# Reordering all five instruction queues of an audio-tower block (attention and a top-2 mixture of experts) on eight cores

## The chip, the cores and the metric

One Trainium2 chip, all eight cores. Each core runs the same program on four of the 32 sequences, and no data passes between cores. The metric is the device time in microseconds (us) of the slowest core of one execution. The kernel before was run three times: 75.28, 75.88 and 76.59 us, so its median is 75.88 us. In the text PE is the tensor engine, DVE the vector engine, ACT the scalar engine, POOL GpSimd and SP the queue that issues most transfers.

## The reference, cut to what matters

```python
# tokens: 8 samples x 48 channels x 8 dims per patch, projected to 128; a marker token in front
z = einsum('btpc,ocp->bto', patches(x * chan_w + chan_b), conv_w) + sinusoidal(128, 128)
h = concatenate([marker, z], axis=1)                       # 32 x 129 x 128
# attention: 8 heads of 16, rotary on q and k, softmax over 129 keys
q, k, v = split(layernorm(h) @ qkv_w.T + qkv_b)
h = h + (softmax(rope(q) @ rope(k).T / 4) @ v) @ out_w.T + out_b
# mixture of 8 experts, the best two of each token
xf = layernorm(h); logits = xf @ Wg + bg
s, idx = top_k(logits, 2); w = softmax(s)
y_e = gelu(xf @ W1[e] + b1[e]) @ W2[e] + b2[e]              # for all eight experts
h = h + sum over the two chosen of w * y_e
```

## The kernel before, in words

A core holds four batches b = 0 to 3 of 128 patch tokens each, and their four marker tokens as a fifth small tile MT. All work is written out by hand: each engine has one straight list of calls to small helpers, and the order of that list is the order in which the engine runs them. An engine that waits for a semaphore holds back everything behind it in its list. No planner and no due times are in the program.

- **Fold.** The channel weights are folded into the patch projection: `conv_sb` arrives in eight pieces d. DVE builds columns j = 0 and 1 of `weff` (L636, L640), ACT makes the products of column j = 2 (`folded`, L517) and POOL adds them (L314), for `POOL_D` = 8 pieces. PE adds up the channel bias by products with a broadcast column (L1014, L1016). `keep_warm` (L1001) is a product of constants, 512 columns wide, whose result nobody reads: eight at the start, `FRONT_FILL` = 5, 2, 1, 1, 1 ahead of the first pieces, and 2 + 3 + 3 + 2 in the attention stage.
- **Tokens.** `embed(b)` (L1025, L1028) makes the tokens of a batch; DVE takes statistics (`first_stats`, `first_mean`, `first_eps`), POOL the inverse root (`first_root`, L296), DVE normalizes (`first_norm`, L625), PE transposes (`transposes(u)`, L1045) and projects (`project`, L1055; `project_v`, L1065) in three units: batch 0, batch 1, and batches 2 and 3 together. The marker has its own small chain (`marker_setup`).
- **Attention**, batch by batch: `scores(b)` (L1080) into the four PSUM banks 0 to 3; DVE takes the lowest values (`lows(b, n)`, L702, two halves); ACT the exponentials (`exps(b, n)`, L447, four heads each); PE transposes them (`transpose_probs(b, n)`, L1091); a copy brings them to SBUF (`take_pT(b, n)`, ACT L455 or DVE L711); `weigh(b)` (L1106, L1111) multiplies by the values; then `norm`, `transpose_att`, `take_attT`, `project_out` (L1122), `add_out`. `scores(b + 1)` waits until both halves of `exps(b)` are done, since it writes the same banks. ACT scales the keys for it (`pair`, L430) after POOL or DVE have added them (`add_keys`, L326). In the kernel before ACT does both halves of `take_pT` for batches 0 and 1, and half 0 of 2 and 3.
- **Experts**, in two groups g of two batches (the second with the marker tile): `transpose_x2(g)` (L1161), ACT copies it twice (`take_x2T`, L481 and L482), `gate_logits(g)` (L1171), on DVE the choice of two experts (`take_logits` to `split_gate`), `transpose_gates(g)`, and per expert n = 0 to 15 `hidden(n)` (L1186 to L1190, three products), `gelu` (ACT L499), `spread_gate(n)` (L1215), `give_gate(n)` (DVE L874) and `expert_out(n)` (L1234), which adds into a PSUM bank. `hidden(n)` waits for `gelu` n - 2, `spread_gate(n)` for `give_gate` n - 2. `add_y(g)` (L880) and the output transfer end a group.

SP issues `early`, four `conv` pieces, the marker, `following` (identity, positions, expert picks), `x` of batches 0 and 1, `wqkv`, `x` of batch 2, `main` (biases and tables), `x` of batch 3, then the later weights. ACT's queue issues the other four `conv` pieces.

## Time and profile before

| what | us |
|---|---|
| three runs, median | 75.28, 75.88, 76.59: 75.88 |
| the profiled execution, whole time | 75.57 |
| its slowest core (4), first to last instruction | 73.8 |
| its seven other cores | 71.4 to 72.2 |
| PE busy on core 4 | 66.2 (90%) |
| DVE, ACT, POOL busy on core 4 | 42.6, 36.8, 23.5 |

The profiled execution took 1.8 us more than its slowest core's span; that part lies outside the instructions. A row of a timeline gives start, duration, engine, line, what is written and read, the count of merged instructions, and in brackets the idle time just before with what ended it. Matmuls overlap by about 0.15 us in it, so that the work of PE is best read from start to start.

### The profile page before, as it was taken

Reading aid. Unit: us, or ns where it says so; the run is one execution under the profiler, and the core shown is the slowest. Engines: PE = TensorE matmul, PEld = TensorE weight load, DVE = VectorE, ACT = ScalarE, POOL = GpSimd, SP = SyncE. Lnnn points to the kernel's source line nnn. Section 1 sums busy time; section 2 is a strip of 40 time slices with the busy share of each in tenths; the row PEclk is TensorE's granted clock in tenths of the full one; section 3 lists DMA queues with packets and bytes.
Section 4 is the critical chain, followed back from the end, with each engine's and each line's share of the span. In section 5 each row is a group of like instructions: output and inputs, shape, how many; then the busy total and the mean of one; then the engine's idle time right before and its main releaser. Section 6 shows DMA issues by size and latency. Waiting matters only on the chain.

```text
span 73.8 us, 1500 instructions; the slowest of 8 cores (71.4 to 73.8 us)
## 1 busy us (share of the span) xinstructions
PE 66.2 (90%) x487; PEld 55.9 (76%) x490; DVE 42.6 (58%) x164; ACT 36.8 (50%) x108; POOL 23.5 (32%) x57
## 2 busy tenths in 40 slices
PE   5999689999899999999999999959976989999940
PEld 2338469999769678797697989849866969999930
DVE  0046389376999754153899678767649624243530
ACT  0574319055749999786467795152232035244000
POOL 6809077244459793683041200222100000000000
PEclk9999999999999999999999999999997589999998
DMA  0978999984000000000000000000000000200002
GB/s 4 291 131 256 266 245 305 312 310 169 24 4 4 0 0 0 13 0 0 0 0 0 0 0 0 9 0 0 0 0 0 4 0 0 71 9 0 0 0 72
DMA packets 3448, 4.61 MB, mean 63 GB/s; under 512 B 488, under 2 KB 3056, under 8 KB 3440
## 3 DMA queue, kind: packets, MB, share of 16 engines
q1 hardware_dynamic: 2864, 3.73, 16.7%
q10 hardware_dynamic: 576, 0.79, 4.1%
q8 instruction: 4, 0.07, 0.4%
q14 instruction: 4, 0.03, 0.1%
HBM read 4.25 MB, written 0.26 MB: 61 GB/s over the span
## 4 chain that ended last, share of the span: by engine, by line
PE 66%; DMA 12%; DVE 6%; ACT 6%; issue 4%; ACTq 2%; POOL 1%; DVEq 0%
PE banks L1234 12%; DMA conv_sb<-convw 12%; PE banks L1111 9%; PE banks L1091 4%; PE banks L1025 4%; PE banks L1186 4%; PE banks L1014 3%; PE banks L1215 3%; ACT probs L447 3%; PE banks L1190 3%; PE banks L1187 3%; PE banks L1080 3%; PE banks L1001 2%; PE banks L1122 2%; PE banks L1106 2%
## 5 line engine op out<-in xcount | busy, mean ns | idle before, releaser
L1234 PE MATMUL banks<-w_sb,hid 128*128 128x128 f32 x80 | 12.5, 293 | 0.9 <-DVE hid L874 0.9
L1234 PEld LDWEIGHTS banks<-w_sb,hid 128*128 128x128 f32 x80 | 11.0, 203 | 1.2 <-DVE hid L874 1.1
L296 POOL TENSOR_TENSOR rstd<-var_eps,power 128x1 f32<-128x1 f32 (+1 forms) x10 | 5.7, 571 | 17.3 <-DVE var_eps L783 12.5
L874 DVE TENSOR_TENSOR hid<-banks,hid 128x256 f32<-128x256 f32 (+1 forms) x16 | 6.7, 424 | 7.4 <-PE banks L1215 7.4
L447 ACT ACTIVATE probs<-banks,low 128x129 f32<-128x129 f32 x32 | 8.8, 382 | 2.3 <-DVE low L702 2.3
L1001 PE MATMUL banks<-const-bfloat16-1.0 128*128 128x512 bf16 x25 | 8.9, 477 | 1.0 <-PEq L1377 0.8
L499 ACT ACTIVATE hid<-banks,main_sb 128x256 f32<-128x256 f32 (+1 forms) x16 | 7.3, 473 | 4.5 <-PE banks L1190 4.5
L1111 PEld LDWEIGHTS banks<-v,probsT 128*128 128x128 f32 x64 | 7.5, 192 | 0.0
L1111 PE MATMUL banks<-v,probsT 128*128 128x17 f32 x64 | 7.4, 258 | 0.0
L1186 PE MATMUL banks<-x2T_hi,w_hi 128*128 128x256 f32 (+1 forms) x16 | 6.2, 386 | 1.2 <-ACT hid L499 1.2
L702 DVE TENSOR_REDUCE low<-banks 128x4 f32<-128x516 f32 x8 | 5.3, 689 | 3.1 <-PE banks L1080 3.1
L1014 PEld LDWEIGHTS banks<-conv_sb,early_sb 128*128 128x128 f32 x42 | 5.5, 190 | 1.9 <-DMA conv_sb<-convw 1.6
L640 DVE SCALAR_TENSOR_TENSOR weff<-conv_sb,early_sb,weff 128x128 f32<-128x128 f32 x14 | 4.9, 399 | 3.2 <-DMA conv_sb<-convw 3.2
L1014 PE MATMUL banks<-conv_sb,early_sb 128*128 128x128 f32 x42 | 5.9, 279 | 1.0 <-DMA conv_sb<-convw 1.0
L1001 PEld LDWEIGHTS banks<-const-bfloat16-1.0 128*128 128x128 bf16 x28 | 3.2, 123 | 4.1 <-issue 3.5
L1215 PE MATMUL banks<-gateT,spread 128*128 128x256 f32 (+1 forms) x16 | 5.4, 334 | 0.1
L517 ACT ACTIVATE folded<-conv_sb,early_sb 128x128 f32<-128x128 f32 x8 | 2.9, 394 | 4.1 <-DMA conv_sb<-convw 4.1
L1190 PE MATMUL banks<-x2T_lo,w_hi 128*128 128x256 f32 (+1 forms) x16 | 4.8, 300 | 0.0
L1187 PE MATMUL banks<-x2T_hi,w_lo 128*128 128x256 f32 (+1 forms) x16 | 4.8, 298 | 0.0
L1186 PEld LDWEIGHTS banks<-x2T_hi,w_hi 128*128 128x128 f32 x16 | 3.3, 208 | 1.9 <-ACT hid L499 1.6
L1055 PE MATMUL banks<-xnT,wqkv_sb 128*128 128x128 f32 (+1 forms) x24 | 4.5, 316 | 0.2 <-DVE rope_b L679 0.2
L1091 PE MATMUL banks<-following_sb,probs 128*128 128x128 f32 x32 | 4.6, 274 | 0.0
(144 smaller groups left out, 129.4 us busy)
## 6 DMA issues: line engine op xcount, KB each, us to landing
w_sb<-w SPq DMA_DIRECT2D x2, 512.0 KB, 9.4
conv_sb<-convw ACTq DMA_DIRECT2D x4, 192.0 KB, 5.7
conv_sb<-convw SPq DMA_DIRECT2D x4, 192.0 KB, 7.6
x_sb<-xt SPq DMA_DIRECT2D x4, 192.0 KB, 8.8
wqkv_sb<-wqkv SPq DMA_DIRECT2D x1, 320.0 KB, 8.3
out<-h SPq DMA_DIRECT2D x2, 128.0 KB
main_sb<-main SPq DMA_DIRECT2D x1, 215.5 KB, 9.0
following_sb<-following SPq DMA_DIRECT2D x1, 132.0 KB, 8.3
```

The costliest lines, as they stand in the source:

```text
L447: ins = nc.scalar.activation(probs[:, s, i, :], bank(i // 2)[:, (i % 2) * KEYS:(i % 2 + 1) * KEYS], ACT.Exp, bias=low[:, s, i:i + 1], scal ...
L499: nc.scalar.activation(hid[:, n % HID_BUFS, 0:cols], bank(HID_BANK[n % 2])[:, 0:cols], ACT.Gelu, bias=const("b1")[:, e:e + 1]).then_inc(ge ...
L874: v.tensor_tensor(hid[:, n % HID_BUFS, 0:cols], bank(SHARE_BANK[n % 2])[:, 0:cols], hid[:, n % HID_BUFS, 0:cols], ALU.mult).then_inc(gated, 1)
L1001: mm(bank(n), one_bf16.to_broadcast([P, P]), one_bf16.to_broadcast([P, 512]), start=True, stop=True)
L1014: mm(bank(4)[:, 0:HID], c.to_broadcast([P, P]), conv_sb[:, d, j, :], start=(j == 0 and d == 0), stop=False)
L1091: ins = nc.tensor.transpose(bank(PT_BANK[n])[:, i * P:(i + 1) * P], probs[:, b % 2, n * HALF + i, 0:TOKENS], ident)
L1111: ins = mm(bank(PV_BANK[b])[:, i * VH:(i + 1) * VH], probsT[:, s, i, :], v1[:, b, i, :], start=False, stop=(i == HEADS - 1), skip_group_ch ...
L1186: mm(dst, w1_hi[:, e, :], x2T_hi[:, cols], start=True, stop=False)
L1187: mm(dst, w1_lo[:, e, :], x2T_hi[:, cols], start=False, stop=False)
L1190: mm(dst, w1_hi[:, e, :], x2T_lo[:, cols], start=False, stop=True).then_inc(hid_ready, 1)
L1215: mm(bank(SHARE_BANK[n % 2])[:, 0:cols], spread[:, e, :], gateT[:, g, 0:cols], start=True, stop=True).then_inc(share_ready, 1)
L1234: ins = mm(bank(Y_BANK[g])[:, c], hid[:, n % HID_BUFS, c], w2_sb[:, e, :], start=False, stop=(e == EXPERTS - 1), skip_group_check=True)
```

## The change

- The lists of PE, DVE, ACT and POOL are written in a new order, down to single calls; the expert loop is unrolled. On PE the marker's transposition comes after `embed(2)`, `embed(3)` after the projections of batch 0, `scores(3)` right after the second `transpose_att`; `hidden(7)` to `hidden(9)` stand around `gate_logits(1)`, and `expert_out` 11 to 15 stand at the end in a row.
- `take_pT(0, 1)` and `take_pT(1, 1)` go from ACT to DVE.
- `POOL_D` is 7: the last addition of column j = 2 of `weff` is a fused multiply and add on DVE.
- `FRONT_FILL` is 5, 0, 0, 0, ...: five constant products fewer; in the attention stage there are 6 in place of 10.
- `x` of batch 0 is issued ahead of `following`.
- Some helpers are cut in two (`take_x2T` into `round_x2T` and `take_x2T`, which now waits for the first; `norm`, `marker_max`, `marker_heads`, `split_gate`), with a semaphore wait between the parts.
- Waits move with the calls: `embed(3)` waits for `setup_taken`, `project_out(0)` for `wo_in`.

```diff
-POOL_D = 8
+POOL_D = 7
-FRONT_FILL = (5, 2, 1, 1, 1, 0, 0, 0)
+FRONT_FILL = (5, 0, 0, 0, 0, 0, 0, 0)
...
+            sp.dma_start(x_sb[:, 0], xt[0]).then_inc(x_in[0], 16)
             sp.dma_start(following_sb[:, :], following).then_inc(following_in, 16)
-            for b in range(2):
-                sp.dma_start(x_sb[:, b], xt[b]).then_inc(x_in[b], 16)
+            sp.dma_start(x_sb[:, 1], xt[1]).then_inc(x_in[1], 16)
...
# POOL, the new list (it was: roots 0 to 3, marker bias, bias 0, keys 1, queries 1, bias 1, v 0 and 1, ...)
+            marker_root()
             first_root(0)
+            add_marker_out_bias()
+            add_out_bias(0)
             first_root(1)
             first_root(2)
+            add_out_bias(1)
+            copy_v(0)
+            split_w1(0)
+            split_w1(1)
             first_root(3)
+            split_w1(2)
+            split_w1(3)
+            split_w1(4)
+            add_out_bias(2)
+            split_w1(5)
+            copy_v(1)
+            add_out_bias(3)
+            copy_v(2)
+            copy_v(3)
             add_keys(1)
             add_queries(1)
             add_keys(2)
             add_keys(3)
             weigh_marker(0)
+            add_queries(2)
+            add_queries(3)
...
# ACT
+            def take_x2T(g):
+                act.wait_ge(x2T_rounded, g + 1)
...
             take_v(1)
             take_xnT(2)
+            exps(0, 0)
+            take_v(2)
+            exps(0, 1)
             pair(1, 0)
             pair(1, 1)
             take_pT(0, 0)
-            take_pT(0, 1)
...
# DVE
+            for d in range(POOL_D, PER_CHAN):
+                dve.wait_ge(weff_pool, d - 1)
+                at = POOL_J * PER_CHAN + d
+                v.scalar_tensor_tensor(out=weff[:, POOL_J, :], in0=conv_sb[:, d, POOL_J, :],
+                                       scalar=const("cw")[:, at:at + 1], in1=weff[:, POOL_J, :],
+                                       op0=ALU.mult, op1=ALU.add).then_inc(weff_pool, 1)
...
+            marker_variance()
+            add_positions()
             first_stats(0)
...
             add_out(0)
...
             lows(3, 0)
+            add_out(1)
...
# PE, attention
+            pe.wait_ge(pT_taken[0], 1)
+            keep_warm(PT_BANK[0], 2)
             weigh(0)
+            keep_warm(PT_BANK[1], 1)
...
             scores(2)
+            pe.wait_ge(taken["q"], 3)
+            keep_warm(PV_BANK[1], 1)
+            transpose_att(0)
+            keep_warm(PV_BANK[1], 1)
             weigh(1)
-            keep_warm(PT_BANK[1], 3)
+            keep_warm(PT_BANK[1], 1)
             transpose_probs(2, 0)
+            project_out(0)
+            transpose_att(1)
+            scores(3)
+            project_out(1)
+            transpose_probs(2, 1)
+            marker_scores()
+            transpose_probs(3, 0)
             weigh(2)
             marker_transpose()
+            transpose_probs(3, 1)
             transpose_x2(0)
             marker_values()
             transpose_att(2)
             gate_logits(0)
             hidden(0)
+            project_out(2)
...
# PE, experts (it was: expert_out(n), hidden(n + 4), spread_gate(n + 2) for each n)
+            spread_gate(4)
+            expert_out(2)
+            spread_gate(5)
+            transpose_x2(1)
+            spread_gate(6)
+            expert_out(3)
+            spread_gate(7)
+            hidden(7)
+            gate_logits(1)
+            hidden(8)
+            hidden(9)
+            expert_out(4)
+            hidden(10)
...
+            expert_out(6)
+            expert_out(7)
+            transpose_gates(1)
+            hidden(13)
+            hidden(14)
...
+            expert_out(11)
+            expert_out(12)
+            expert_out(13)
+            expert_out(14)
+            expert_out(15)
```

## Rows read from the trace of the kernel before

**Rows 1.** The page: span, busy time, granted clock in 40 slices

```profile
span 73.8 us, 1500 instructions; the slowest of 8 cores (71.4 to 73.8 us)
PE 66.2 (90%) x487; PEld 55.9 (76%) x490; DVE 42.6 (58%) x164; ACT 36.8 (50%) x108; POOL 23.5 (32%) x57
PEclk9999999999999999999999999999997589999998
```

**Rows 2.** The view of all cores: span and mean granted TensorE clock

```profile
core 1: 72.2 us, clock 1.000
...
core 3: 71.9 us, clock 1.000
core 4: 73.8 us, clock 0.973
```

**Rows 3.** Timeline of PE on core 4, experts: start, us, instruction, [idle before, releaser]

```profile
48.11 0.27 PE L1118 MATMUL banks<-following_sb,att 128*128 128x128 f32 x1
49.21 0.39 PE L1186 MATMUL banks<-x2T_hi,w_hi 128*128 128x256 f32 x1 [0.82 <-ACT hid L499]
...
53.73 0.74 PE L1171 MATMUL banks<-main_sb,x2T 128*4 128x8 f32 x6 [0.18 <-ACT x2T L482]
...
56.07 1.14 PE L1234 MATMUL banks<-w_sb,hid 128*128 128x128 f32 x4 [0.94 <-DVE hid L874]
...
61.01 0.39 PE L1186 MATMUL banks<-x2T_hi,w_hi 128*128 128x260 f32 x1 [0.38 <-ACT hid L499]
```

**Rows 4.** The same view on core 3, whose clock stays up

```profile
55.63 0.71 PE L1234 MATMUL banks<-w_sb,hid 128*128 128x128 f32 x4 [0.94 <-DVE hid L874]
...
59.04 0.39 PE L1186 MATMUL banks<-x2T_hi,w_hi 128*128 128x260 f32 x1 [0.27 <-ACT hid L499]
```

**Rows 5.** Timeline of DVE on core 4 around 55 us

```profile
54.50 0.17 DVE L801 TENSOR_TENSOR logits<-banks,main_sb 128x16 f32<-128x16 f32 x1 [1.58 <-PE banks L1171]
...
55.61 0.41 DVE L874 TENSOR_TENSOR hid<-banks,hid 128x256 f32<-128x256 f32 x1
```

**Rows 6.** The chain that ended last, core 4: start, us, what

```profile
23.16 2.08 ACT probs L447 x8
...
28.87 0.66 PE banks L1001 x3
...
35.88 0.65 PE banks L1080 x8
```

**Rows 7.** Timeline of PE on core 4: fold, scores(0), gate_logits(0)

```profile
10.82 2.27 PE L1014 MATMUL banks<-conv_sb,early_sb 128*128 128x128 f32 x18 [0.35 <-DMA conv_sb<-convw]
...
21.28 0.72 PE L1080 MATMUL banks<-k_pair,q_all 32*128 32x258 f32 x8
...
42.88 0.51 PE L1171 MATMUL banks<-main_sb,x2T 128*128 128x8 f32 x4
```

**Rows 8.** Instructions on x_sb: issue of batch 2, and all times to landing

```profile
L271 SPq DMA_DIRECT2D x_sb<-xt x1: 707/707/707, 6.3 to 6.3; - x1
...
DMA to landing us min/median/max: 8.3/8.8/9.2
```

**Rows 9.** Timeline of ACT and DVE on core 4: the copies of transposed probabilities

```profile
25.28 1.29 ACT L455 COPY probsT<-banks 128x512 f32<-128x512 f32 x2
34.86 0.69 DVE L711 COPY probsT<-banks 128x512 f32<-128x512 f32 x1 [1.11 <-PE banks L1091]
```

**Rows 10.** Timeline of ACT on core 4: the two copies of the second group

```profile
53.02 0.38 ACT L481 CAST x2T_hi<-banks 128x260 fp32r<-128x260 f32 x1 [2.68 <-PE banks L1161]
53.29 0.38 ACT L482 COPY x2T<-banks 128x260 f32<-128x260 f32 x1
```

**Rows 11.** Timeline of POOL on core 4: additions beside DVE and alone

```profile
11.28 2.10 POOL L314 TENSOR_TENSOR weff<-weff,folded 128x128 f32<-128x128 f32 x3 [0.35 <-ACT folded L517]
...
21.72 0.46 POOL L326 TENSOR_TENSOR k_all<-rope_a,rope_b 128x128 f32<-128x128 f32 x1 [0.75 <-DVE rope_b L679]
...
31.67 1.69 POOL L362 TENSOR_TENSOR w_lo<-w_sb,w_hi 128x128 fp32r<-128x128 f32 x4 [0.71 <-ACT w_hi L475]
```

More of the change, by code:

```diff
@@ L581, in _ @@
             take_gateT(0)
+            gelu(0, 3)
             take_attT(3)
-            for e in range(3, EXPERTS):
-                gelu(0, e)
-                if e == 5:
-                    take_x2T(1)
-                if e == 6:
-                    tanh(1)
+            gelu(0, 4)
+            gelu(0, 5)
+            gelu(0, 6)
+            round_x2T(1)
+            take_x2T(1)
+            gelu(0, 7)
+            gelu(1, 0)
+            gelu(1, 1)
+            tanh(1)
+            gelu(1, 2)
+            gelu(1, 3)
+            gelu(1, 4)
             take_gateT(1)
-            for e in range(EXPERTS):
-                gelu(1, e)
+            gelu(1, 5)
+            gelu(1, 6)
+            gelu(1, 7)
         @block.vector
@@ L897, in _ @@
             first_eps(2)
+            first_norm(1)
+            take("q", 0)
+            take("k", 0)
+            add_keys(0)
+            add_queries(0)
             first_stats(3)
             first_mean(3)
+            first_eps(3)
+            take("k", 1)
             first_norm(2)
-            take("k", 0)
-            first_eps(3)
-            add_keys(0)
-            take("q", 0)
             first_norm(3)
-            add_queries(0)
-            take("k", 1)
-            take("q", 1)
@@ new lines, in _ @@
+            give_gate(5)
+            give_gate(6)
+            split_x2T(1)
+            give_gate(7)
+            take_logits(1)
+            sorted_at1 = sort_logits(1)
+            best_gap(1, sorted_at1)
+            places_at1 = best_places(1)
+            names_at1 = best_names(1, places_at1)
+            shares_at1 = shares(1)
+            picked_at1 = pick_best(1, names_at1)
+            given_at1 = give_shares(1, shares_at1, picked_at1)
+            add_shares(1, given_at1)
+            rounded_at1 = round_gate(1)
@@ L992, in _ @@
+            split_gate(1, rounded_at1)
+            add_y(0)
+            give_gate(8)
+            give_gate(9)
+            give_gate(10)
+            give_gate(11)
+            give_gate(12)
+            give_gate(13)
+            give_gate(14)
+            give_gate(15)
             add_y(1)
```

362 lines of the change are left out of this document (179 added, 183 removed).

## The prediction

> **What bounds the kernel now.** I read the page first. PE is busy 90% of a span of 73.8 us, the other engines 58% and less, and the clock row drops in slices 31 to 33 [rows 1]. The view of all cores says where that comes from: core 4 has a mean clock of 0.973 and is the slowest, cores 1 and 3 show 1.000 and end 1.6 and 1.9 us earlier [rows 2]. The same work on both kinds of core, from the first product of `expert_out(4)` to `hidden` of the next stage, takes 61.01 - 56.07 = 4.94 us on core 4 and 59.04 - 55.63 = 3.41 on core 3 [rows 3, 4]. So the low stretch (1.2 GHz, half of the full 2.4) costs 1.53. It comes right behind the thinnest part of PE's list: between 48 and 61 us PE waits 0.82, 0.18, 0.94 and 0.38, in all 2.32 us [rows 3]. From start to start it is more: 1.10 lie between the first two rows, where such a transposition alone takes 0.11, so that wait is 0.99; the durations overlap by 0.1 to 0.15 at each wait, and the four come to about 2.8.
>
> Why these waits? The 0.94 is told by DVE: it takes the logits at 54.50 and goes through the choice of experts, and the `give_gate` for which PE waits starts only at 55.61 behind it [rows 5]. The 0.82 and 0.38 are `hidden` waiting for `gelu`, each time after ACT had been held by a copy earlier in its list. PE's list has work that was ready in all four places (the `hidden` of later experts, `start_y`), but behind the wait. In the attention stage the chain runs through PE and through the exponentials (2.08 us for eight) and holds constant products, 0.66 for three [rows 6].
>
> The sum goes against the profiled execution, 75.57 us, which is 0.31 under the median of 75.88. 75.57 - 73.8 = 1.8 lie outside the span and stay.
>
> **The change part by part.** PE is the path nearly everywhere, so I laid out its new list with the durations of the rows and asked at each wait whether what it waits for is ready.
>
> *Front.* Five constant products fall away. PE waits for the `conv` pieces afterwards anyway (0.35 before 10.82 [rows 7]), so they cost and give 0. `POOL_D` = 7: POOL's last three additions take 2.10 beside DVE, 0.7 each [rows 11]; the last is replaced by a DVE instruction that waits for the sixth. One such addition leaves POOL, one instruction of about 0.35 joins DVE, and both stay under PE's bias products, which run until 13.1 [rows 7]: 0. On SP `x` of batch 0 passes `following`, a place each; both were there before PE got through: 0. The marker's statistics now stand between the fold and `add_positions` on DVE, some 0.65; they make the end of `embed(0)` late by at most 0.1, and the marker's transposition, 0.15, no longer stands ahead of it. `embed(2)` is now reached at about 15.2, and its data, issued at 6.3 with up to 9.2 to landing, are there at 15.5 [rows 8]: +0.3. `embed(3)` comes late enough never to wait for its own. ACT copies the transposed first batch sooner. I get `scores(0)` at 20.9, against 21.28 [rows 7]: -0.4.
>
> *Attention.* ACT loses two copies of 0.5 to 0.6 each and DVE gains two of 0.6 to 0.7 [rows 9]; DVE has room there, and the copy lies beside the second half of the exponentials. But POOL now does six `split_w1`, two biases and three copies, some 3.5 us from 21.2, before `add_keys(1)`, and ACT scales these keys after `exps(0)`, 0.7. By my layout `add_keys(1)` ends at 24.9, `scores(1)` can start at 25.75, where PE's own work ends at 25.7: just in time, no gain. `scores(2)` gains 0.4, and `scores(3)` stands right after the second `transpose_att`, at 34.1 against 35.88 [rows 6], so its exponentials start 1.7 earlier. Most of it is given back: `marker_scores` waits for `add_out(1)`, which stands behind `lows(3, 0)` on DVE (PE waits 0.35, and `transpose_probs(3, 0)` and `weigh(2)` are queued behind). `gate_logits(0)` comes at 41.3 instead of 42.88 [rows 7], of which 0.9 is the constant products. Ten of these become six: 4 x 0.22 [rows 6] = 0.88, bounded by 0 if PE waits for exponentials in their place. I take -0.6, since in two of the four places the exponentials are within 0.2 us of PE. All else in front and attention together, the -0.4 above included: -0.5; the ends are -1.0 (the start of `scores(3)` partly kept) and +2.0 (the third rival).
>
> *Experts.* Here the order counts. `hidden` 8 and 9 stand behind `gate_logits(1)`, `hidden` 10 to 12 between `expert_out` 4 to 6, so that PE has over 3 us of ready work while DVE chooses the experts. `hidden(5)` stands behind two `expert_out`, long after its `gelu`. Each of the four waits of [rows 3] then has other work in its place. Against this, the second copy of `take_x2T` has to wait for the first: it starts 0.27 after it now and could start at 0.38 at the earliest [rows 10], twice +0.1, hidden behind `hidden(7)` in group 1. DVE gives the gates one by one ahead of the choice; what is late next is `spread_gate(4)`, which needs `give_gate(2)` behind `add_out(3)` and its statistics. Of the 2.8 I leave 0.7 (one wait like the 0.82, less a bit): -2.1. Ends: -2.8 and -1.0.
>
> *Clock.* With the waits gone the stretch has no cause left that the trace shows: -1.53. Ends: -1.53 and 0.
>
> Sum: -0.6 - 0.5 - 2.1 - 1.5 = -4.7, so **70.8 us**.
>
> One rule speaks against the first part of POOL's list. First the row: an addition on POOL takes 0.7 beside DVE's fused multiply and add, which read two tiles of SBUF, 0.46 beside the rotary ones, which read PSUM, and 0.42 with DVE idle (1.69 / 4) [rows 11]. The Trainium skill ("SBUF — State Buffer", section "SBUF: two separate sides") says why: VectorE and GpSimd share one pair of ports, taken for a whole instruction, and an instruction of VectorE with two SBUF inputs blocks one of GpSimd that reads SBUF. What VectorE does between 21.2 and 24.9 reads PSUM but for one normalization, so by that rule too POOL's additions stay near 0.43; if the slow row held for them, eight would come 8 x 0.27 = 2.2 us later.
>
> **The rivals.**
> 1. *The clock falls once somewhere, on some core.* The execution counts its slowest core, and eight cores have eight chances. For: there are fewer constant products, and `weigh` is thin work for PE. Against: the thinnest stretch is gone, and in the attention stage of before no core fell. +1.53: 72.4.
> 2. *The waits of the expert stage only move.* DVE and ACT hold their own new lists, and one call late holds the rest. Then only the constant products and some tenths are gained, and the clock falls as before: 75.57 - 1.1 = 74.5; with part of the waits regained, 73.8 to 75.5.
> 3. *Keys come late.* POOL's eleven calls ahead of `add_keys(1)` run at the 0.7 of the slow row; `scores(1)`, `weigh(0)` (its marker product is queued behind the keys) and all behind it slip by 2.2: 73.0.
> 4. *Slower: the clock stays low in the front.* From 6 to 29 us nine of the 28 constant products are gone. If core after core worked at 1.2 GHz there, each stretch would cost about 1.5 as in [rows 3, 4]; from the forecast it takes five, all on one core, to pass 77.4: 70.8 + 7.6 = 78.4. With one to three the kernel is still faster or the same. Against: PE still has all its real products there, and no core fell there before.
> 5. *The change does not do what it says*: the lists are plain code, so the order is certain; I give this nothing.
>
> **How the numbers follow.** Forecast 0.50 (69.4 to 71.8), rival 1 0.21, rival 3 0.12, rival 2 0.12, rival 4 0.05. Two per cent of 75.88 is 1.5, about what a measurement of this kernel tells from no change: faster is below 74.4, slower above 77.4. Faster: 0.50 + 0.21 + 0.12 and a third of rival 2, 0.87. Same: the rest of rival 2, 0.08. Slower 0.05. The range has the best ends of the terms below, -0.9 - 1.0 - 2.8 - 1.5 = -6.2, so 69.4, and takes in rivals 1 and 3 above, up to 73.2; it leaves out rival 2, rival 4 and the tails.
>
> **What would show it.** Right: all cores at a clock of 1.000 within the span; PE without a wait over 0.4 us behind 45 us; the last `expert_out` issued at 65 to 66 us on the slowest core; `scores(3)` near 34. Wrong: a wait of PE before `scores(1)` put down to POOL or `pair` (rival 3); a granted clock under 1 on any core, in the front (rival 4) or later (rival 1); waits of PE on `hid` from DVE or ACT of a sum over 1.5 us (rival 2).

## The result and the profile after

The kernel after takes 0.932 times the time of the kernel before (95% interval 0.922 to 0.943), about 5.1 us less of 75.8. Its four executions took 70.66, 80.85, 70.34 and 83.62 us, median 75.75; in the second and the fourth, two cores of one die ran at a mean clock of 0.77 to 0.83 and ended at 76.6 to 81.8 us, the comparison leaves these two out, and as no trace of them was kept, it stays open where they lost it. The profiled execution is the first, 70.66 us.

The page of after, its slowest core, as [rows 1] of before:

```profile
span 68.8 us, 1485 instructions; the slowest of 8 cores (66.7 to 68.8 us)
PE 61.7 (90%) x481; PEld 53.1 (77%) x481; DVE 44.0 (64%) x167; ACT 36.2 (53%) x105; POOL 22.6 (33%) x56
PEclk9999999999999999999999999999999999999999
```

The share of PE is 90% as before, in a span that is 5.0 shorter: 4.5 us of PE's busy time are gone with it. DVE has 1.4 more, about the two copies of 0.7, ACT 0.6 less. The clock row has no dip. The view of all cores (span, mean granted clock), as [rows 2]:

```profile
core 1: 67.6 us, clock 1.000
core 2: 68.8 us, clock 1.000
```

Core 2 is the slowest now, at full clock. The median core went from 71.9 to 67.6, -4.3. The slowest went from 73.8 to 68.8, -5.0: it stood 1.9 above the median core in before, by the clock, and stands 1.2 above it in after, by something else.

Where the time went is read from the starts of the same pieces of work on PE: each `scores(b)`, `gate_logits(0)`, and the end of the last product of `expert_out`. Medians of the eight cores; behind `scores(0)` the cores of one kernel agree within 0.03 us unless one of them has a low stretch (three single exceptions, of 0.05, 0.1 and 0.2 up to `scores(1)`), so a tenth counts in such a table though the spans scatter by one us and more:

| us | `scores(0)` starts | to `scores(1)` | to `scores(2)` | to `scores(3)` | to `gate_logits(0)` | to the last product's end |
|---|---|---|---|---|---|---|
| before | 20.92 | 4.60 | 4.46 | 5.46 | 7.08 | 26.60 |
| after | 20.36 | 5.45 | 4.34 | 4.21 | 7.14 | 23.32 |
| difference | -0.56 | +0.85 | -0.12 | -1.25 | +0.06 | -3.28 |

In all -4.3: 0.56 ahead of `scores(0)`, 0.46 in the attention stage, 3.28 behind `gate_logits(0)`. But two calls stand on the other side of a cut in the new list. `transposes(2)` stood ahead of `scores(0)` (0.31 us from its start to the next, core 3 of before) and stands behind it; `hidden(0)` stood ahead of `gate_logits(0)` (0.47) and stands behind it. Counted with the same calls in each part, the front gained 0.25, the attention stage 0.30 and the expert stage 3.75. Inside the attention stage `transpose_probs(2, 1)` and `project_out(1)` have moved behind `scores(3)`, so a part of its -1.25 is moved work as well. The gain of the expert stage is seen at once in busy time by stretch: from, to, length, then busy us and instructions of PE, PEld, DVE, ACT and POOL, granted clock, DMA share, GB/s. First after, core 2, a part of the attention stage and one of the expert stage:

```profile
21.00:43.00 22.00, 20.73 (x176) 17.44 (x174) 16.89 (x48) 17.30 (x55) 10.04 (x25) 1.00 0.01 2
...
48.00:61.00 13.00, 13.00 (x111) 12.53 (x110) 9.28 (x44) 6.87 (x18) 1.10 (x2) 1.00 0.04 12
```

And before, core 4, the stretch that has the four waits of [rows 3]:

```profile
47.00:61.00 14.00, 11.59 (x77) 10.15 (x76) 8.55 (x43) 4.21 (x13) 1.22 (x3) 0.88 0.01 2
```

Before got 77 matmul records through in 14 us with 2.4 us idle, partly at half the clock; after gets 111 through in 13 us with no idle time. PE of after, core 2, at the second choice of experts, the place of the 0.94 wait:

```profile
53.02 0.74 PE L1252 MATMUL banks<-main_sb,x2T 128*4 128x8 f32 x6
53.61 0.37 PE L1267 MATMUL banks<-x2T_hi,w_hi 128*128 128x260 f32 x1
53.82 0.28 PE L1268 MATMUL banks<-x2T_hi,w_lo 128*128 128x260 f32 x1
...
54.05 0.28 PE L1267 MATMUL banks<-x2T_hi,w_hi 128*128 128x260 f32 x1
54.17 0.28 PE L1268 MATMUL banks<-x2T_hi,w_lo 128*128 128x260 f32 x1
...
54.41 0.61 PE L1315 MATMUL banks<-w_sb,hid 128*128 128x128 f32 x4
...
57.44 0.48 PE L1281 MATMUL banks<-following_sb,gate_parts 4*16 4x4 f32 x3
```

The logits (L1252) start at 53.02, 0.7 sooner than in [rows 3], and `hidden(8)`, `hidden(9)` (both L1267) and `expert_out(4)` (L1315) run while DVE chooses. The rows show a smaller gain too: the first product of `hidden` takes 0.21 us to the next start behind another kind of product (53.61), and 0.12 behind another `hidden` (54.05). Over the expert stage its 16 first products take 3.2 us in before (core 3), where most `hidden` stand alone, and 2.6 in after (core 6), where half of them come behind another `hidden` or `spread_gate`. Why, no run shows. On DVE the choice lasts from 54.04 to the last split of the gates:

```profile
54.04 0.16 DVE L858 TENSOR_TENSOR logits<-banks,main_sb 128x16 f32<-128x16 f32 x1
...
56.52 0.18 DVE L925 TENSOR_TENSOR gate_parts<-gate,gate_parts 128x24 f32<-128x24 f32 x1
```

That is 2.66 us, and PE comes for its result only at 57.44. From 43 us on no row of PE on core 2 has idle time in brackets. The 22 us of attention still have 1.3 us without PE. The waits that are left, core 2, PE:

```profile
19.04 0.33 PE L1124 MATMUL banks<-following_sb,xn 128*128 128x128 f32 x1 [0.57 <-DVE xn L658]
...
22.84 0.44 PE L1124 MATMUL banks<-following_sb,xn 128*128 128x128 f32 x2 [0.59 <-DVE xn L658]
23.74 0.71 PE L1144 MATMUL banks<-wqkv_sb,xnT 128*128 128x128 f32 x4 [0.46 <-ACT xnT L425]
...
37.35 1.13 PE L1211 MATMUL banks<-k_all,qm_pad 128*128 128x129 f32 x8 [0.22 <-DVE h L777]
```

The first three are `transposes(1)`, `transposes(2)` and `project_v(2)`; the last is `marker_scores`. Behind the first two stands POOL's list, core 2:

```profile
17.33 0.40 POOL L374 TENSOR_TENSOR h<-h,main_sb 4x128 f32<-4x128 f32 x1 [2.37 <-DMA main_sb<-main]
...
18.07 1.05 POOL L296 TENSOR_TENSOR rstd<-var_eps,power 128x1 f32<-128x1 f32 x2
...
20.49 0.87 POOL L359 TENSOR_TENSOR w_lo<-w_sb,w_hi 128x128 fp32r<-128x128 f32 x2 [0.24 <-ACT w_hi L485]
21.32 0.55 POOL L296 TENSOR_TENSOR rstd<-var_eps,power 128x1 f32<-128x1 f32 x1
21.83 1.28 POOL L359 TENSOR_TENSOR w_lo<-w_sb,w_hi 128x128 fp32r<-128x128 f32 x3
```

Two things stand here. `first_root(3)` (L296 at 21.32) is queued behind two `split_w1`; `transposes(2)` needs it. And `first_root(1)` (L296 at 18.07) is queued behind `add_marker_out_bias` and `add_out_bias(0)`, which need `main`. In the old list the roots had nothing of `main` ahead of them. On core 2 `main` lands late, and the chain that ended last goes through it:

```profile
6.75 10.45 DMA main_sb<-main
17.70 0.40 POOL h L338
18.10 0.52 POOL rstd L296
18.64 0.36 DVE xn L658
```

On cores 0 and 5 the same addition (L374) starts at 15.47 and 14.87, on core 2 at 17.33. That is what holds core 2 behind its neighbours in this execution, and nothing in the prediction spoke of it.

### The profile page after: what moved, and what is told of

Read it like the earlier page. It is cut to its first block, busy times and chain, and to the rows that moved or that the text cites. A ratio compares the mean times of both kernels' runs of the same rounds, so it can differ in the third digit from the quotient of the medians.

```text
span 68.8 us, 1485 instructions; the slowest of 8 cores (66.7 to 68.8 us)
## 1 busy us (share of the span) xinstructions
PE 61.7 (90%) x481; PEld 53.1 (77%) x481; DVE 44.0 (64%) x167; ACT 36.2 (53%) x105; POOL 22.6 (33%) x56
## 2 busy tenths in 40 slices
DMA packets 3448, 4.61 MB, mean 67 GB/s; under 512 B 488, under 2 KB 3056, under 8 KB 3440
## 4 chain that ended last, share of the span: by engine, by line
PE 61%; DMA 15%; SPq 8%; POOL 4%; DVE 3%; issue 3%; ACT 2%; DVEq 0%; POOLq 0%
DMA main_sb<-main 15%; PE banks L1315 13%; PE banks L1190 10%; PE banks L1170 5%; PE banks L1267 3%; PE banks L1159 3%; PE banks L1296 3%; PE banks L1271 3%; PE banks L1268 3%; PE banks L1134 3%; SPq L264 2%; PE banks L1078 2%; DVE xn L658 2%; PE banks L1211 2%; PE banks L1305 2%
## 5 line engine op out<-in xcount | busy, mean ns | idle before, releaser
L1315 PE MATMUL banks<-w_sb,hid 128*128 128x128 f32 x80 | 10.5, 275 | 0.0
L1315 PEld LDWEIGHTS banks<-w_sb,hid 128*128 128x128 f32 x80 | 9.8, 191 | 0.0
L296 POOL TENSOR_TENSOR rstd<-var_eps,power 128x1 f32<-128x1 f32 (+1 forms) x10 | 5.5, 551 | 12.9 <-DVE var_eps L840 10.6
L1078 PE MATMUL banks<-const-bfloat16-1.0 128*128 128x512 bf16 x19 | 7.0, 502 | 0.8 <-PEq L1490 0.8
L1078 PEld LDWEIGHTS banks<-const-bfloat16-1.0 128*128 128x128 bf16 x19 | 2.3, 131 | 4.3 <-issue 3.5
L1267 PE MATMUL banks<-x2T_hi,w_hi 128*128 128x256 f32 (+1 forms) x16 | 5.3, 329 | 0.0
L1296 PE MATMUL banks<-gateT,spread 128*128 128x256 f32 (+1 forms) x16 | 4.4, 324 | 0.0
L1170 PEld LDWEIGHTS banks<-following_sb,probs 128*128 128x128 f32 x32 | 3.7, 141 | 0.4
```

The lines of the kernel that those rows point to most:

```text
L1078: mm(bank(n), one_bf16.to_broadcast([P, P]), one_bf16.to_broadcast([P, 512]), start=True, stop=True)
L1170: ins = nc.tensor.transpose(bank(PT_BANK[n])[:, i * P:(i + 1) * P], probs[:, b % 2, n * HALF + i, 0:TOKENS], ident)
L1267: mm(dst, w1_hi[:, e, :], x2T_hi[:, cols], start=True, stop=False)
L1296: mm(bank(SHARE_BANK[n % 2])[:, 0:cols], spread[:, e, :], gateT[:, g, 0:cols], start=True, stop=True).then_inc(share_ready, 1)
L1315: ins = mm(bank(Y_BANK[g])[:, c], hid[:, n % HID_BUFS, c], w2_sb[:, e, :], start=False, stop=(e == EXPERTS - 1), skip_group_check=True)
```

## The experiments

The theory after this comparison: (a) the new list of the expert stage gives about 3.3 us by itself; (b) the low stretch of before is caused by the thin part of PE's list ahead of `expert_out(4)`; (c) of the front and attention, only the four constant products gain, and POOL's new list gives part of it back. The rivals: the two halves need each other; the clock falls for another reason; POOL's list costs nothing since PE bounds.

"Median core" below is the median span of the cores that had their clock, over all executions of a kernel: 71.9 for before (71.8 in one group of runs), 67.6 for after. "Fell" counts cores with a mean clock of 0.91 to 0.98, of those that are left when cores below 0.91 are taken out; one low stretch gives 0.975 and about 1.4 us (73.2 against 71.8). In the runs of before taken beside the experiments 61 of 216 cores fell, and its medians are 75.11 to 75.46. The profiled execution of each kernel, cut as in the table above:

| us | `scores(0)` | to (1) | to (2) | to (3) | to the gates | to the end |
|---|---|---|---|---|---|---|
| before | 20.92 | 4.60 | 4.46 | 5.46 | 7.08 | 26.60 |
| expert stage alone | 20.75 | 4.61 | 4.45 | 5.47 | 7.47 | 23.44 |
| front and attention alone | 20.00 | 5.45 | 4.34 | 4.22 | 7.79 | 27.07 |
| gap filled | 20.96 | 4.60 | 4.45 | 5.47 | 7.07 | 26.58 |
| before, nine products fewer | 21.01 | 4.60 | 4.34 | 5.39 | 7.08 | 26.60 |
| after | 20.36 | 5.45 | 4.34 | 4.21 | 7.14 | 23.32 |
| after, front's five back | 20.17 | 5.46 | 4.34 | 4.21 | 7.15 | 23.31 |
| after, all nine back | 20.74 | 5.46 | 4.64 | 4.65 | 7.14 | 23.31 |
| roots first | 20.52 | 5.75 | 4.34 | 4.21 | 7.14 | 23.32 |
| copies on ACT | 20.12 | 5.46 | 4.34 | 4.21 | 7.15 | 23.32 |
| keys first | 20.11 | 5.26 | 4.34 | 4.21 | 7.15 | 23.31 |
| roots and keys | 20.05 | 5.27 | 4.58 | 4.21 | 7.15 | 23.31 |
| roots, keys, copies | 20.16 | 5.27 | 4.59 | 4.21 | 7.15 | 23.32 |
| no products in attention (the four cores that kept the clock) | 19.96 | 5.45 | 4.35 | 3.87 | 7.14 | 23.31 |

The first column scatters by a few tenths from execution to execution with the landing of the transfers; the others don't. Mind the cut at the gates: `hidden(0)` stands ahead of `gate_logits(0)` in the four kernels with the old expert stage (26.58 to 27.07 in the last column) and behind it in the others.

**The expert stage alone**: before, with the lists of after from the end of the attention stage on (PE from `marker_values` on), and the cut helpers that they need.

```diff
 # ACT
-            take_x2T(0)
-            nc.scalar.activation(warm_act[:, :], one, ACT.Gelu)
+            nc.scalar.activation(warm_act[:, :], one, ACT.Gelu)
+            round_x2T(0)
+            take_x2T(0)
...
 # PE and DVE in the same way, to the end of the lists
```

> The kernel before up to marker_values, with the new order of the expert stage behind it on PE, ACT and DVE. Theory: the gain lies mostly there. From gate_logits(0) to the last product the changed kernel takes 23.0 us on the median core, the one before 26.3: spans of undisturbed cores near 72.0 - 3.3 = 68.7, no core below a clock of 0.99 within its span, time about 70.6 to 71.2. Rival (the new front and attention stage are what makes the new expert stage fit): PE waits again between 48 and 61 us, spans near 70.5 or more, time above 72.5.

Measured: median core 68.9, so -3.0. The executions took 72.83, 75.49, 75.43, 75.45 and 83.56 us, and no ratio is given for them. Their length is the clock's: 7 of the 36 cores left fell. Core 7, PE, then its windows:

```profile
43.30 0.61 PE L1205 MATMUL banks<-main_sb,x2T 128*128 128x8 f32 x4 [0.66 <-ACT x2T L485]
```

```profile
40.00:44.00 4.00, 3.28 (x28) 2.89 (x26) 2.20 (x8) 3.46 (x8) 0.42 (x1) 0.98 0.00 0
44.00:47.00 3.00, 3.00 (x13) 2.35 (x13) 2.28 (x20) 0.95 (x3) 0.00 (x0) 0.50 0.00 0
```

With the old list ahead of it PE waits 0.66 for `x2T` before `gate_logits(0)` (7.47 in the table where after has 7.14), since `hidden(0)`, which filled this place in before, now comes behind. Behind that wait the granted clock is 0.50, 1.2 GHz, on two of the eight cores of this execution: 13 matmul records in 3 us. So the new list of the expert stage gives 3.2 behind `gate_logits(0)` by itself (23.44 against 26.60) and loses 0.4 ahead of it, and what is left, 2.8, is more than the 2.1 of the prediction's sum.

**The front and attention alone**: after, with the lists of before from the same points on.

```diff
 # lists of after up to here; from here those of before (PE from marker_values() on)
-            hidden(7)
-            gate_logits(1)
-            hidden(8)
-            hidden(9)
-            expert_out(4)
+                expert_out(n)          # in the loop of before, each followed by
+                hidden(n + 4)          # hidden(n + 4) and spread_gate(n + 2)
```

> The other half: the changed kernel up to marker_values, with the old order of the expert stage. Theory: the front and the attention stage bring 1.0 us at gate_logits(0) on the median core (42.5 to 41.5), the old expert stage keeps its waits and, on some core, its stretch at the low clock: spans near 71.0, the slowest one 72 to 72.8, time 74.0 to 74.8. If the two halves add up, this gain and that of the late half come to the 4.3 us of the median core. Rival (the halves help only together): no gain here, 75.5.

Measured: median core 71.6, -0.3; times 77.7, 75.53, 82.68, 87.54 and no ratio; 10 of the 28 cores left fell. The old waits are back, here on core 0:

```profile
48.48 0.39 PE L1252 MATMUL banks<-x2T_hi,w_hi 128*128 128x256 f32 x1 [0.82 <-ACT hid L512]
...
55.46 0.71 PE L1300 MATMUL banks<-w_sb,hid 128*128 128x128 f32 x4 [0.93 <-DVE hid L927]
```

They are the 0.82 and 0.94 of [rows 3] to a hundredth. The halves give 3.0 and 0.3 by the median core, and both together 4.3, so 1.0 comes only when they are joined. From `scores(0)` to the end, without the scatter of the first column, it is 1.65: -2.76 with the expert stage alone, +0.67 with front and attention alone, -3.74 with both. So the rival was right in part. The rows say where this lies. The expert stage alone loses its 0.66 wait for `x2T` (0.96 from `transpose_att(2)` to `gate_logits(0)`, where before has 0.11). Front and attention alone loses 27.07 - 26.60 = 0.47 behind `gate_logits(0)`; of the 7.79 up to it, 0.65 more than in after, all is `hidden(0)`, which takes 0.68 here (40.99 to 41.67 on core 0) where it took 0.47 in before. That these losses come from lists of DVE and ACT that were made for a later `scores(3)` is argued and not shown; which call of them it is was not tried.

**The gap filled**: before, with four constant products in the place of the 0.94 wait.

```diff
+                if n == 4:
+                    keep_warm(GATE_BANK[1], 4)
                 expert_out(n)
```

> The kernel before with four more constant products ahead of expert_out(4), where PE waits 0.94 us; nothing else moves. Theory (the clock falls because that stretch is thin): no core falls to 1.2 GHz before its last product, the slowest core loses the 1.5 us, the median core keeps its 72.0, time 74.0 to 74.4. Rival (the fall has another cause, or is chance of that one core): one core or more again at a mean clock of 0.97, time 75.5 as before.

Measured: 74.46, 74.24, 73.75 and 74.37 us, ratio 0.983 (0.976 to 0.990). The median core is unchanged (71.75), and 0 of 32 cores fell. PE on core 3:

```profile
54.39 1.05 PE L1001 MATMUL banks<-const-bfloat16-1.0 128*128 128x512 bf16 x4
55.48 0.71 PE L1234 MATMUL banks<-w_sb,hid 128*128 128x128 f32 x4
```

The products fill the wait and nothing else, `expert_out(4)` starts at 55.48 where it started at 55.63 in [rows 4]. So the clock term is a term by itself and can be had without any reordering, for one line. The wait alone does not decide: all eight cores of before have it, and 155 of the 216 cores above kept the clock. Its size in the metric is 1.7% of 75.5, 1.3 us, and not 1.53: when the stretch is gone the next slowest core counts, 72.0 to 72.7 here, not the median one.

**Nine constant products out of before**: five in the front, four in the attention stage.

```diff
-FRONT_FILL = (5, 2, 1, 1, 1, 0, 0, 0)
+FRONT_FILL = (5, 0, 0, 0, 0, 0, 0, 0)
...
-            keep_warm(PT_BANK[1], 3)      # behind weigh(0), and again behind weigh(1)
+            keep_warm(PT_BANK[1], 1)
```

> The kernel before with the five constant products of the front and four of the attention stage (two after each of weigh(0) and weigh(1)) left out. Theory: the front ones are worth 0, the other four 0.6 us together (0.88 less what PE then waits for exponentials), spans near 71.4 on undisturbed cores, time about 75.0, with the low stretch of 56 us still there. Rival (the fills hold the clock): cores fall to 1.2 GHz in the front or the attention stage, each stretch costing about 1.5 us, time 76 to 78.

Measured: median core 71.8 against 71.9, a gain of 0.1 and not 0.6 to 0.9; 10 of the 34 cores left fell, about as in before. The executions took 82.58, 82.75, 79.0, 74.96 and 79.24 us, and no ratio is given for them. PE on core 3:

```profile
28.19 0.38 PE L1001 MATMUL banks<-const-bfloat16-1.0 128*128 128x512 bf16 x1
28.40 1.34 PE L1091 MATMUL banks<-following_sb,probs 128*128 128x128 f32 x8
```

The eight transpositions take 1.34 in place of the 1.03 that they take behind three products: they wait inside the row for the exponentials. In the table the four products come to 0.12 + 0.07 = 0.2 us, of a length of 0.88. In the old order they were nearly free, since they filled a wait.

**All constant products back, in after.** Two kernels: the five of the front alone (first), and the front's and the attention's four (second).

```diff
-FRONT_FILL = (5, 0, 0, 0, 0, 0, 0, 0)
+FRONT_FILL = (5, 2, 1, 1, 1, 0, 0, 0)
...
 # second kernel only, behind weigh(0) and weigh(1)
-            keep_warm(PT_BANK[1], 1)
+            keep_warm(PT_BANK[1], 3)
```

> The changed kernel with the five constant products of the front put back; it is also the ground on which the next ones stand. Theory: PE waits for the conv pieces there, so they cost 0: time 70.3 to 70.8 as the changed kernel. Rival (their removal was worth something, 5 x 0.22 at most): 71.0 to 71.8.

> The changed kernel with all the constant products back: five in the front, and three instead of one after each of weigh(0) and weigh(1). Against the kernel with those of the front alone this tells the worth of the four. The prediction's term: +0.6, so 71.1, with spans of the median core from 67.6 to 68.2. Rivals: +0.88 when PE never waits for the exponentials there; 0 when it always does (70.5).

Measured: front's five, 70.59 us (70.42 to 71.27), ratio 0.940 (0.934 to 0.947), median core 67.7 for 67.6: no worth that can be told from the scatter. All nine, 71.03 us (70.31 to 71.21), ratio 0.943 (0.937 to 0.949), median core 68.45. By the table the attention's four are worth 0.30 + 0.44 = 0.74 in the new order. PE on core 5 of the second:

```profile
28.86 0.81 PE L1078 MATMUL banks<-const-bfloat16-1.0 128*128 128x512 bf16 x3
```

The row is no longer than it is in the old order; what has changed is that nothing behind it waits, so it is paid in full. The same four places, behind `weigh(0)` and `weigh(1)`, cost 0.2 in the old order and 0.74 in the new one. They are not quite the four that the change took out: by the two lists those stood ahead of `transpose_probs(0, 0)` and of `transpose_probs(3, 0)`, and between `scores(1)` and `scores(3)` both kernels have six. The first of these kernels, with the front's five back, is what the next edits are made on and compared with.

**Roots first on POOL.**

```diff
             first_root(0)
+            first_root(1)
+            first_root(2)
             add_marker_out_bias()
             add_out_bias(0)
-            first_root(1)
-            first_root(2)
             add_out_bias(1)
+            first_root(3)
             copy_v(0)
             split_w1(0)
             split_w1(1)
-            first_root(3)
```

> With the constant products of the front; on POOL first_root(1) and first_root(2) stand ahead of the marker's and batch 0's bias (which wait for main), and first_root(3) ahead of copy_v(0) and the two split_w1. Theory (in the changed kernel the front is held by POOL: on core 2 the root waits 2.37 us for main to land): scores(0) 0.4 earlier on the median core and up to 1.5 on a core where main lands late, the slowest core is then no longer 1 us behind, time 69.5 to 70.0. Rival (what is won is lost again at scores(1), for which the keys on POOL and the scaled keys on ACT decide): spans of the median core unchanged, time 70.3 to 70.6.

Measured: 70.32 us (70.05 to 72.55), ratio 0.934 (0.929 to 0.940); median core 67.8, unchanged. Core 6, PE, then ACT:

```profile
25.63 0.72 PE L1159 MATMUL banks<-k_pair,q_all 32*128 32x258 f32 x8 [0.41 <-ACT k_pair L440]
```

```profile
24.88 0.70 ACT L440 ACTIVATE k_pair<-k_all,main_sb 128x129 f32<-128x129 f32 x2 [0.67 <-POOL k_all L323]
```

`transposes(2)` comes 1.12 behind `scores(0)` on every core, where it came 1.30 to 1.36. But POOL now waits for `first_root(3)`'s variance with `copy_v(0)` and the `split_w1` queued behind it, so the keys of batch 1, at the end of that list, come later: ACT waits 0.67 for `k_all` and PE 0.41 for ACT. From `scores(0)` to `scores(1)` it is 5.75 in place of 5.46: 0.2 won, 0.5 lost. Four of the six executions had a slowest core of 68.2 to 68.4, against 68.5 to 68.8 in four of five without the edit, which would fit the late `main` on core 2 of after. But it is not shown: in the profiled execution without the edit the chain of the slowest core (4) goes through the landing of `x` of batch 2, 9.47 us, and the kernel with the keys first (below), whose roots stand behind `main` too, has slowest cores of 67.6 to 68.0 in the five of its six executions in which every core kept its clock. The other two executions had one low stretch on one core. The one that was profiled, core 3, lies in the front: PE waits 0.91 for `x` until 14.91, and the granted clock is 0.50 from 18 to 20 us.

**The copies back on ACT.**

```diff
 # ACT
             take_pT(0, 0)
+            take_pT(0, 1)
 # DVE
-            take_pT(0, 1)
 # and the same for batch 1
```

> With the constant products of the front; take_pT(0, 1) and take_pT(1, 1) back on ACT, each behind its first half. Theory (ACT is what DVE takes load from): two copies of 0.5 to 0.6 ahead of pair(2) and exps(1, 0), and ahead of exps(2, 0): exps(1) and exps(2) start 0.5 later each, PE waits for them, +0.5 to +1.0: 71.0 to 71.5. Rival (ACT has room): 70.5.

Measured: 70.22 us (70.01 to 71.51), ratio 0.936 (0.928 to 0.944), median core 67.6. Nothing, in the table neither (5.46, 4.34, 4.21 with and without). My theory wanted 0.5 to 1.0 slower. ACT on core 5 with two copies:

```profile
25.28 1.05 ACT L465 COPY probsT<-banks 128x512 f32<-128x512 f32 x2
```

And without the second:

```profile
25.22 0.56 ACT L465 COPY probsT<-banks 128x512 f32<-128x512 f32 x1
...
27.01 2.19 ACT L457 ACTIVATE probs<-banks,low 128x129 f32<-128x129 f32 x8 [0.24 <-DVE low L745]
```

Without its second copy ACT waits 0.24 for the lowest values, and what it saves ends in that wait. The move of the copies is worth nothing here.

**Keys first on POOL.**

```diff
             split_w1(0)
             split_w1(1)
             first_root(3)
+            add_keys(1)
             split_w1(2)
             split_w1(3)
             split_w1(4)
             add_out_bias(2)
+            add_queries(1)
             split_w1(5)
...
             copy_v(3)
-            add_keys(1)
-            add_queries(1)
```

> The changed kernel with the constant products of the front and only the keys and queries of batch 1 moved up on POOL, the roots where they were. Theory (without the earlier roots PE reaches scores(1) just when the keys are there): nothing gained, 70.4 to 70.7, median core 67.7. Rival (POOL's late keys already cost in the changed kernel): 70.1 or less.

Measured: 69.73 us (69.45 to 70.85), ratio 0.925 (0.921 to 0.929), the best of all; median core 67.2, -0.5. So the theory of no gain is wrong. But the table says that the rival's reason is wrong as well: from `transposes(2)` to `scores(1)` nothing is won (4.14 on core 6 in both kernels), only from `scores(0)` to `transposes(2)`, 0.19 on every core. That is not the keys. DVE, the two normalizations before `transposes(2)`, and POOL beside them, core 6. Without the edit:

```profile
20.48 0.92 DVE L658 TENSOR_SCALAR xn<-h,mean_var,rstd 128x128 f32<-128x128 f32 x2
```

```profile
20.45 1.28 POOL L359 TENSOR_TENSOR w_lo<-w_sb,w_hi 128x128 fp32r<-128x128 f32 x3
```

With it:

```profile
20.06 0.73 DVE L658 TENSOR_SCALAR xn<-h,mean_var,rstd 128x128 f32<-128x128 f32 x2
```

```profile
20.23 0.49 POOL L323 TENSOR_TENSOR k_all<-rope_a,rope_b 128x128 f32<-128x128 f32 x1 [0.16 <-DVE rope_b L722]
```

The two normalizations take 0.92 (once 0.97) on all eight cores where a `split_w1` starts just before them, and 0.73 where `add_keys(1)` holds POOL back by 0.16 until the first is under way. The kernel with the roots first has 0.73 too; there a copy stands in that place. One core settles it: on core 3 of front and attention alone the normalizations start at 20.15 and `split_w1` only at 20.32, they take 0.73, and `scores(1)` comes 5.26 behind `scores(0)` as here, where the seven others have 0.92 and 5.45. So 0.2 of the gain is a clash between POOL and DVE that the edit happens to avoid. The rest of the 0.5 lies in `scores(0)` and the end of the span, and I can't tell it from the scatter of the landings.

**Both, and both with the copies on ACT.** The edits of the last three, first two and then all three.

> As the kernel with the roots first, and add_keys(1) moved up on POOL behind the first two split_w1, add_queries(1) behind add_out_bias(2). Theory (the 0.4 won at transposes(2) was lost at scores(1), where PE waited 0.41 for the scaled keys, the third rival's mechanism): that wait goes, the median core ends 0.4 earlier than with the front's constant products alone (67.7 to 67.3), time 69.8 to 70.1. Rival (the exponentials hold that place): 70.3 again, PE waits elsewhere.

> Roots and keys first, and both copies of the transposed probabilities of batches 0 and 1 on ACT. With the roots where they were this move cost nothing (70.2 against 70.6). Theory (the attention stage is bound by PE, not by ACT or DVE): again nothing, 69.8 to 70.1. Rival (with PE earlier, ACT becomes the bound): +0.3 to +0.5 against the kernel with roots and keys first.

Measured: 70.13 us (69.58 to 71.21), ratio 0.930 (0.925 to 0.935), and 70.01 us (69.81 to 70.70), ratio 0.932 (0.927 to 0.936); median core 67.6 in both. The copies are again worth nothing. Roots and keys keep the 5.27 up to `scores(1)` and lose 0.24 up to `scores(2)` (4.58 for 4.34). POOL and PE on core 1 with both:

```profile
20.31 0.55 POOL L296 TENSOR_TENSOR rstd<-var_eps,power 128x1 f32<-128x1 f32 x1 [1.82 <-DVE var_eps L708]
...
26.64 0.42 POOL L349 TENSOR_TENSOR marker_v<-vm,probs 128x136 f32<-128x136 f32 x1
```

```profile
27.16 0.47 PE L1185 MATMUL banks<-marker_v,following_sb 128*128 128x136 f32 x2
```

With the keys alone, on the same core:

```profile
25.79 0.41 POOL L349 TENSOR_TENSOR marker_v<-vm,probs 128x136 f32<-128x136 f32 x1
```

```profile
26.55 0.39 PE L1185 MATMUL banks<-marker_v,following_sb 128*128 128x136 f32 x2
```

`first_root(3)` put early waits 1.82 for its variance, with `copy_v` and the splits behind it; everything after slips, and `weigh_marker(0)`, the last of them, comes 0.84 behind the start of `scores(1)` instead of 0.33. The marker's product, the first of `weigh(0)` on PE, needs it: 1.36 behind `scores(1)` instead of 1.09. That is the 0.24.

**No constant products at all in the attention stage**: the six of after taken out.

```diff
-            keep_warm(PT_BANK[0], 2)
             weigh(0)
-            keep_warm(PT_BANK[1], 1)
 # and likewise the two around transpose_att(0) and the one behind weigh(1)
```

> The changed kernel with the constant products of the front, and the six of the attention stage left out. Theory (PE is bound by its work there, so each is worth up to 0.22): undisturbed cores end 0.8 to 1.3 earlier (66.4 to 66.9); but with less work on PE in that stage cores fall to 1.2 GHz for a stretch, each costing 1.3 to 1.5, so the slowest core gains nothing: 70 to 71.5. Rival (the clock does not need them): no core below 0.99, time 69.3 to 69.8.

Measured: 73.47 us (72.84 to 73.88), ratio 0.971 (0.965 to 0.976). The median core is the fastest of all, 67.0; by the table 0.35 of its gain is in the lists (3.87 for 4.21), since the exponentials are waited for elsewhere. But 26 of 64 cores fell, 22 of them to about 0.925, at some 4 us each: from `scores(0)` to `gate_logits(0)` core 4 takes 24.84 and core 3 20.79. All cores' view:

```profile
core 3: 66.7 us, clock 1.000
core 4: 71.4 us, clock 0.926
```

Windows of core 4, then of core 3:

```profile
24.00:30.00 6.00, 5.62 (x47) 4.66 (x46) 4.21 (x9) 5.62 (x18) 4.45 (x12) 1.00 0.01 3
35.00:45.00 10.00, 10.00 (x71) 9.01 (x71) 6.94 (x24) 6.23 (x17) 1.73 (x4) 0.74 0.00 0
```

```profile
24.00:30.00 6.00, 5.60 (x53) 4.53 (x51) 4.13 (x10) 5.13 (x16) 4.03 (x10) 1.00 0.01 3
35.00:45.00 10.00, 9.77 (x87) 9.35 (x86) 8.82 (x46) 7.09 (x20) 1.92 (x4) 1.00 0.00 0
```

On core 4 the clock falls at 30 us. In the 6 us before, PE had been busy 5.62 us there and 5.60 on core 3, which keeps its clock; with the six products (core 5 of the kernel without the edit) it is 6.00. From 30 to 40 us the granted clock of core 4 is then 0.50; between 35 and 45 us PE is busy all the time there and gets 71 matmul records through, and on core 3 it gets 87. This is the mechanism of the prediction's rival 4, moved to the attention stage. The profiled execution of after has it neither in its front nor in its attention stage.

## Why the prediction was right or wrong

The profiled execution took 70.66 against a forecast of 70.8. That closeness is in part luck: the steps were further off than that, and their errors lay in opposite directions.

*Front: the number held, one wait and one move not seen.* `scores(0)` gained 0.56 for 0.4, 0.31 of it since `transposes(2)` now stands behind it. `scores(0)` starts at 20.75 to 21.01 in the four kernels with the old front and at 19.96 to 20.74 in the ten with the new one; which of the front's changes gave the rest was not tried. No worth of its constant products can be told from the scatter, as laid out. The layout lacked the roots' new place behind `main` in POOL's list: `main` was never asked for as a releaser. In after it costs core 2 most, and the slowest core is the metric.

*Attention: too large, and hidden by a move.* The sum took -0.6 and -0.5 up to `gate_logits(0)`, and it came 1.0 sooner; but 0.47 of that is `hidden(0)`, moved behind it, which the sum did not name. With the same calls in each part, front and attention gained 0.55 for the 1.1. If the four constant products gave about the 0.74 that four cost behind `weigh(0)` and `weigh(1)`, the rest of the new attention order gave back 0.4. `scores(3)` was to come 1.7 sooner, measured 1.1: `transposes(2)` waits 0.59 and `project_v(2)` 0.46, and the layout had neither. `marker_scores` waits 0.22 for `add_out(1)`, laid out with 0.35. The copies were counted as relief of ACT; moving them is worth 0.

*Rival 3, keys late: not so.* It took 2.2 for additions at the slow row of 0.7. They ran at 0.42 to 0.43 (1.28 for three at 21.83 in after), as the prediction's nearer row had it. With the keys first nothing is won behind `transposes(2)`, so "just in time" was right. The clash of POOL and DVE was looked for on the wrong engine: not POOL's additions grew, but two normalizations of DVE, from 0.73 to 0.92. The Trainium skill ("SBUF — State Buffer", section "Who interferes with whom") says that `tensor_scalar` can run in a mode that takes the port pair shared with GpSimd, and that the later of the two to issue is blocked, whichever it is. The direction agrees with the rows, also in that the normalizations keep their 0.73 when they start first; in which mode the normalization ran, no run here shows.

*Experts: right in kind, mis-sized. This is the step that missed.* The term was -2.1, with an end at -2.8. Measured: -3.28 behind `gate_logits(0)`, or -3.75 for the same calls, beyond the best end in both; with the new list alone -3.16 by the same cut. The mistake was to take the four waits as the whole of what an order can win, and to leave 0.7 of them. In after none is left behind 43 us, and of the 3.75 the four held about 3.0 from start to start on core 3 of before (0.98, 0.33, 1.10, 0.61). The rest is mostly the 0.6 that the first products of `hidden` take less in the new order, and some waits of 0.1 to 0.25. The last `expert_out` was issued at 65.72 on core 2, within the 65 to 66 given.

*Clock: right in cause, a little too large.* Filling the gap alone, with every part of the table unchanged, takes the low stretches away: 0 of 32 cores fell against 61 of 216. On a core it costs 1.51 (28.11 from `gate_logits(0)` to the end on core 4 of before, 26.60 on the median core), as the 1.53 had it. In the metric it is worth 1.3, as the next slowest core then counts. That a thin place takes the clock is not certain for any one place: PE of after is busy 0.94 of the 2 us from 21 to 23 (core 6), and all its cores kept the clock there. In after and its seven variants that keep at least six constant products in the attention stage 6 of 340 cores fell, one low stretch each: rival 1 is real but rare.

So the errors lay in opposite directions. Without the clock the sum had 3.2 and the median core gained 4.3: 1.65 more in the expert stage, 0.55 less ahead of it. And the sum let the slowest core end 0.4 above the median one (1.9 - 1.53), where it ended 1.2 above, with `main` late on core 2. Rival 2 (the waits only move) fell in after, since PE has no wait left in the expert stage; it is what happens to the front and attention when they are changed alone. Rival 4 did not come about in the profiled execution of after, and the last experiment shows its mechanism in the attention stage once the six products are gone.

The fastest version was after with the five front products back and the keys of batch 1 early on POOL, 69.73 us, ratio 0.925 (0.921 to 0.929). Over after, 0.932 (0.922 to 0.943), the times alone do not show it; the table does, by 0.2.

## What to carry to other kernels

When one engine is busy 90% of the time, read its waits from start to start and ask of each whether its list has ready work behind it, and cut the profile at fixed pieces of work: such a table resolved tenths where spans and medians did not, and showed that an edit won something for another reason than the one it was made for. Check that the same calls lie between two cuts in both lists: here one call that had changed sides made 0.47 us look like a gain of the wrong stage. A single long wait can cost more than its length, since the clock can fall behind it; four constant products in it are a one-line test that here gave 1.7%. When a side engine's list is rewritten, ask of each short call what it now stands behind (a late transfer, a wait of 1.8 us) and price constant products anew in the new order, since the same four cost 0.2 in one and 0.74 in the other.

## What the runs showed of the hardware

The granted clock can fall, from 1.00 to 0.50, with PE busy nearly all the time. Without constant products in the attention stage PE was busy 5.62 of the 6 us before the fall on one core, and 5.60 of the same 6 us on a core that stayed at 1.00. Which cores fall differs from execution to execution. Removing four of ten cost nothing in clock; removing all ten took about 4 us on a third of the cores.

A normalization on DVE (128 x 128, SBUF to SBUF) takes 0.34 alone and 0.50 with a `split_w1` on POOL started just before it, so the two of them 0.92 in place of 0.73, on every core of every kernel with that order but one, on which `split_w1` started 0.17 after the first of them and they took 0.73.

`main` landed 10.45 us after its issue on core 2, and POOL's first use of it started 1.9 and 2.5 us sooner on cores 0 and 5 of the same execution. With short work on POOL queued behind it, this set which core was the slowest in that execution.
